# Differential attention: two softmax maps combined by two scalings and a plain add instead of one scaling and a fused multiply-add

## The edit

The combine is split by map. For the first map, as soon as its two exponentials are done (`sEXP` at 4s+2, where before the whole combine waited for 4s+4), the row sum is added up on one column, inverted, and the map is scaled in place. The same follows for the second map after its two exponentials, with one more operation that multiplies the inverse by -lam before the scaling in place. The two scaled maps are then added by `tensor_tensor`, where before one `scalar_tensor_tensor` multiplied the second map and added the first. Per step there are eight VectorE operations instead of five. The place of `combine` in VectorE's program is not changed. The same edit is made in both phases of the program; it is shown once.

```diff
+SMALL = 7
...
-                    ve.wait_ge(sEXP, 4 * s + 4)
-                    ve.tensor_tensor(ss[:, 2 * r:2 * r + 2], acc[:, a4:a4 + 4:2], acc[:, a4 + 1:a4 + 4:2],
-                                     OP.add).then_inc(sST, 1)
-                    ve.wait_ge(sST, 4 * s + 1)
-                    ve.reciprocal(rr[:, 2 * r:2 * r + 2], ss[:, 2 * r:2 * r + 2]).then_inc(sST, 1)
-                    ve.wait_ge(sST, 4 * s + 2)
-                    ve.tensor_scalar(gg[:, r:r + 1], rr[:, 2 * r + 1:2 * r + 2], neglam[:, h:h + 1], None,
-                                     OP.mult).then_inc(sST, 1)
-                    ve.tensor_scalar(pa_, pa_, rr[:, 2 * r:2 * r + 1], None, OP.mult).then_inc(sST, 1)
-                    ve.wait_ge(sST, 4 * s + 4)
-                    ve.scalar_tensor_tensor(pa_, pb_, gg[:, r:r + 1], pa_, OP.mult, OP.add).then_inc(sD, 1)
+                    for a, part in ((0, pa_), (1, pb_)):
+                        tot, inv = ss[:, 2 * r + a:2 * r + a + 1], rr[:, 2 * r + a:2 * r + a + 1]
+                        done = SMALL * s + 3 * a
+                        ve.wait_ge(sEXP, 4 * s + 2 + 2 * a)
+                        ve.tensor_tensor(tot, acc[:, a4 + 2 * a:a4 + 2 * a + 1],
+                                         acc[:, a4 + 2 * a + 1:a4 + 2 * a + 2], OP.add).then_inc(sST, 1)
+                        ve.wait_ge(sST, done + 1)
+                        ve.reciprocal(inv, tot).then_inc(sST, 1)
+                        ve.wait_ge(sST, done + 2)
+                        if a == 0:
+                            ve.tensor_scalar(part, part, inv, None, OP.mult).then_inc(sST, 1)
+                        else:
+                            ve.tensor_scalar(gg[:, r:r + 1], inv, neglam[:, h:h + 1], None,
+                                             OP.mult).then_inc(sST, 1)
+                            ve.wait_ge(sST, done + 3)
+                            ve.tensor_scalar(part, part, gg[:, r:r + 1], None, OP.mult).then_inc(sST, 1)
+                    ve.wait_ge(sST, SMALL * (s + 1))
+                    ve.tensor_tensor(pa_, pa_, pb_, OP.add).then_inc(sD, 1)
```

## The computation

```
attn1 = softmax(q1 @ k1.T / sqrt(128))          # per head, 2048 x 2048
attn2 = softmax(q2 @ k2.T / sqrt(128))
out   = (attn1 - lam[h] * attn2) @ v
x = layernorm(x + concat_heads(out) @ o_w.T)
q, s = int8 quantisation of x by token;  x = layernorm(x + (q @ weight.T) * s * w_scale + bias)
```

## The kernel as it stood

| | before |
|---|---|
| time, median of 3 runs | 2320.97 us (2317.73 to 2659.29) |
| profiled execution, own time | 2323.58 us |
| its span, slowest core (all cores) | 2322.0 us (2304.1 to 2322.0) |
| TensorE (PE) busy | 2229.1 us, 96% |
| VectorE (DVE) busy | 1454.0 us, 63% |
| ScalarE (ACT) busy | 1249.5 us, 54% |
| granted TensorE clock, mean | 0.983 of full |
| chain that ended last | PE 89%, DMA 5%, DVE 3% |

### One profiled run, no edit

The page is one execution under the profiler, slowest core; times in us unless marked ns, Lnnn a source line. Parts: engine busy times, 40 slices in busy tenths (PEclk is TensorE's granted clock), DMA queues, the critical chain, the costliest instruction groups (busy, mean ns, idle before and its releaser), DMA issues.

```text
span 2322.0 us, 32600 instructions; the slowest of 8 cores (2304.1 to 2322.0 us)
## 1 busy us (share of the span) xinstructions
PE 2229.1 (96%) x10240; PEld 1004.9 (43%) x10240; DVE 1454.0 (63%) x2245; ACT 1249.5 (54%) x2286; POOL 84.4 (4%) x157
## 2 busy tenths in 40 slices
PE   7799999999999999999999999999996979999995
PEld 3344444444444444444444444444442434444442
DVE  1166666666666666666666666666674747777777
ACT  0166666666666666666666666666774711111121
POOL 1000000000000000000000000000001010000000
PEclk9899999999999999999999999999997989999998
DMA  9866767676767766676677676756569973333322
GB/s 147 116 117 104 117 106 124 105 122 114 127 115 118 119 117 119 111 128 118 114 119 119 113 122 108 120 108 107 111 114 235 164 211 109 109 109 117 111 91 82
DMA packets 660550, 280.79 MB, mean 121 GB/s; under 512 B 635552, under 2 KB 638112, under 8 KB 655904
## 3 DMA queue, kind: packets, MB, share of 16 engines
q1 hardware_dynamic: 638352, 194.96, 43.5%
q0 software_dynamic: 22032, 83.76, 20.7%
HBM read 157.16 MB, written 33.42 MB: 82 GB/s over the span
## 4 chain that ended last, share of the span: by engine, by line
PE 89%; DMA 5%; DVE 3%; SPq 1%; issue 1%; ACT 0%; DVEq 0%; POOL 0%; ACTq 0%; POOLq 0%
PE psP L277 45%; PE psS L301 18%; PE psO L315 9%; PE psS L617 8%; PE psO L637 4%; PE psP L637 4%; DMA dt<-p 2%; PE psS L277 1%; SPq L240 1%; DMA vv<-vt 1%; DMA wr<-w 1%; PE psO L277 1%; DMA xw<-xT 1%; DMA osc<-ot 1%; DVE tf L804 0%
## 5 line engine op out<-in xcount | busy, mean ns | idle before, releaser
L398 ACT ACTIVATE p<-psS 128x1024 bf16<-128x1024 f32 x1024 | 1048.7, 1024 | 597.2 <-PE psS L301 567.3
L277 PE MATMUL psP<-xw,wr 128*128 128x512 bf16 x4896 | 1223.5, 380 | 29.6 <-DMA wr<-w 16.7
L277 PEld LDWEIGHTS psP<-xw,wr 128*128 128x128 bf16 x4896 | 479.9, 98 | 611.6 <-issue 37.7
L301 PE MATMUL psS<-qk 128*128 128x512 bf16 x2048 | 611.2, 380 | 24.3 <-ACT p L398 24.3
L427 DVE SCALAR_TENSOR_TENSOR p<-p,gg 128x2048 bf16<-128x2048 bf16 x245 | 576.2, 2352 | 25.8 <-DVE p L425 0.5
L411 DVE CAST qk<-psP 128x512 bf16<-128x512 f32 x245 | 168.8, 689 | 273.3 <-PE psP L277 273.3
L301 PEld LDWEIGHTS psS<-qk 128*128 128x128 bf16 x2048 | 200.3, 98 | 268.2 <-issue 28.7
L315 PE MATMUL psO<-dt,vv 128*128 128x512 bf16 x992 | 255.4, 380 | 0.0
L678 ACT ACTIVATE dump<-xr 128x1024 bf16<-128x1024 f32 (+1 forms) x70 | 68.8, 983 | 290.2 <-DVE xr L809 288.4
L398 ACT ACTIVATION_READ_ACCUMULATOR p<-psS 128x1 f32 x1024 | 199.2, 195 | 0.0
L425 DVE TENSOR_SCALAR p<-p,rr 128x2048 bf16<-128x2048 bf16 x245 | 182.4, 744 | 0.5 <-issue 0.5
(11 more groups left out here) (105 smaller groups left out, 894.8 us busy)
## 6 DMA issues: line engine op xcount, KB each, us to landing
wr<-wqkv POOLq DMA_DIRECT2D x75, 512.0 KB, 6.9
out<-xr SPq DMA_DIRECT2D x15, 1024.0 KB, 3.9
xr<-x SPq DMA_DIRECT2D x12, 1024.0 KB, 4.9
xw<-xT POOLq DMA_DIRECT2D x16, 512.0 KB, 7.3
wob<-wo POOLq DMA_DIRECT2D x16, 512.0 KB, 10.4
osc<-ot SPq DMA_DIRECT2D x63, 128.0 KB, 3.2
oc<-osc SPq DMA_DIRECT2D x12, 512.0 KB, 5.6
xw<-wob POOLq DMA_DIRECT2D x10, 512.0 KB, 12.0
```

The costliest lines, as they stand in the source:

```text
L277: mm = te.matmul(bank, wr[:, (i % WSLOTS) * 2048 + c * 128:(i % WSLOTS) * 2048 + (c + 1) * 128], xw[:, tb * 8192 + c * 512:tb * 8192 + (c ...
L301: mm = te.matmul(psS[k % 2][:, n * 512:(n + 1) * 512], q, qk[h % 2][:, k0:k0 + 512], start=True, stop=True)
L398: sc.activation(out, psS[k % 2][:], AF.Exp, scale=INV_SQRT_HD, accum_out=acc[:, (s % 4) * 4 + j:(s % 4) * 4 + j + 1]).then_inc(sEXP, 1)
```

## Forecast, written ahead of the run

TensorE was taken to set the pace in all 256 attention steps, with VectorE's work fitting within each; only the combine exposed at the end counted, so 2321 - 1 = 2320 us, range 2309 to 2332.

## Timing with the edit

The kernel needs nearly the same time, 0.29% less.

| | before | after |
|---|---|---|
| time, median | 2323.82 us (2317.73 to 2756.83, 13 runs) | 2316.36 us (2314.29 to 2739.65, 13 runs) |
| median of the undisturbed executions | 2321.4 us (9) | 2316.0 us (10) |
| ratio | | 0.9971, 95% interval 0.9961 to 0.998 |
| profiled execution, own time | 2323.58 us | 2318.37 us |
| span of the slowest core / mean of the 8 cores | 2322.0 / 2314.0 us | 2316.8 / 2310.5 us |

A small gain, 0.3%, inside the forecast range and well inside 2%.

The account below looks back on a forecast made before the run.

Parts of the forecast that it names:

- its one term: End of attention, before the last transpose and first quantisation: the combine is exposed once, -1.4 to +0.2 us.
- the forecast's one microsecond: The 1 us taken off 2321 us, for the combine exposed once at the end of attention.
- VectorE's work fits into a step: Attention steps: combine 3.1 to 4.7 us, with casts 4.0 to 5.6, plus 0.5 of gaps, against a 6.5 us step.
- The upper bound: The last add of a combine taking 2.35 us, like the fused operation; VectorE's work still fits the step.
- Nobody waits for a map during the stream: Attention stream: maps are consumed eight steps later; TensorE's waits on VectorE are one of 12.9 us, on a v cast.
- With the first map's half already done the latency falls from 3.86 to 2.4 to 4.0 us: Each attention step: latency from last exponential to finished map, 3.86 us before, 2.4 to 4.0 us after.
- Exposed once, at the end, for -1.4 to +0.2 us: Combine latency counts only at attention's end, before the last transpose and first quantisation: -1.4 to +0.2 us.
- The casts come late, 60 x 1 us, 2380 us: Strongest way to slower: add 2.35 us, projection banks free 1 us late in one step of four; slower's chance 0.04.
- The forecast's own sum: VectorE's operations and casts per attention step, 4.0 to 5.6 us plus 0.5 of gaps, fit 6.5 us even at upper bound.

## Review

### Why the prediction was right in the time and wrong in its one term

**The measured outcome in one sentence.** The change made the kernel 0.3% faster (2316.0 against 2321.4 us in the median of undisturbed executions, ratio 0.9971, 0.9961 to 0.998), because TensorE sets the pace in all but the last 20 steps of attention (6.5% of the span), whatever the combine does, and because some microseconds came back where the last head's transposes meet weight loads. The first is shown. Of the second the place is shown, the step from the change to the gain only read from the two traces.

**That the time lay in the range: partly luck.** The forecast was one microsecond less, 2320 us, with a range of 11 us to either side. The gain was 5.4 us on the slowest core and 2.5 us on the mean of the cores, and none of it came from where the forecast's one microsecond was to come from.

**VectorE's work fits into a step: right.** The forecast said that the operations of a combine take 3.1 to 4.7 us after the change, with the add between 0.74 and 2.35 us, against 3.63 before, and that TensorE would not notice. The add took 1.225 us and the sum is 3.57 us. The start of step 236 is at 1717.2 us before and 1717.4 us after. The upper bound was tried as well, in a form of the kernel in which plain copies stand for the transposes: with a last add of 2.29 us TensorE lost 1.2 us in 1600 of the stream.

The forecast had drawn on the Trainium skill, "VectorE: DVE Perf Modes", section "What auto-detection actually checks", by which a plain 16-bit add runs in a twofold mode. The trace agrees: 1225 ns for 2048 bf16 elements, where the fused operation took 2352 ns.

**Nobody waits for a map during the stream: right up to step 236.** The only wait on VectorE in the projections stayed one of 10 to 13 us on a cast of v, and it is the transpose of v that this cast waits for: with plain copies in place of the transposes the wait is gone. In the last 20 steps somebody does wait, as the failed step below says.

**"With the first map's half already done the latency falls from 3.86 to 2.4 to 4.0 us": half right.** The 3.86 us count from the start of the first sum; from the end of the last exponential it was 4.06 us. From there the finished map takes 3.13 us in two steps of four after the change. In the other two it takes 3.93 and 4.80 us, against 4.06 and 4.53. The reason is VectorE's program order, which the change leaves alone: where a cast ends later than the fourth exponential, the early half is not early, and eight operations in a row are 0.27 us longer than five.

**"Exposed once, at the end, for -1.4 to +0.2 us": the step that failed.** At that place, the map of step 255, the combine became longer, 4.60 us against 4.34, since VectorE is adding the residual just before. The forecast had looked for TensorE's waits on VectorE alone. TensorE's largest wait in the kernel before, 24.3 us in all and 16.8 at once on core 4, is on ScalarE in the last head, and ScalarE waits there for the transposes to take finished maps out of their buffers. The gain came from this passage: of 3.5 us on the mean of the cores of the two profiled executions, 1.9 in steps 236 to 247, 0.8 in steps 248 to 254, and 1.1 less the 0.3 of the longer combine around the last transpose. The 1.9 are about as large as their own uncertainty in one pair of executions, with cores between 81.6 and 92.4 us; the 0.8 are firmer, since seven cores of eight stand at 36.5 us after, the time of this stretch when nothing waits in it, and only two did before. Over all undisturbed cores on record the mean span fell by 2.5 us, from 2313.0 (188 spans) to 2310.5 us (88 spans), so that the pair overstates the gain by about 1 us. The slowest core, which is the time, fell from 2322.0 to 2316.8 us, more than the mean, since the cores now lie closer together.

**What makes this passage wait is the weight traffic: shown.** With plain copies in place of the transposes, half of them cut to 128-byte chunks, the changed kernel took 2302.5 us; with most of the weight loads around the start of the last head cut to a sixteenth it took 2281.8 us, steps 236 to 247 went from 88.0 to 66.4 us, and TensorE's longest wait there, 21 us, was gone. The combine was the same in both. For the kernel with transposes this was not run.

**Why the change gains there: in one stretch read from the traces, in the other open, in neither isolated.** For the 0.8 us of steps 248 to 254 the traces of all eight cores agree: the combine of step 248 is 0.93 us shorter, its transpose is issued 1.06 us ahead of a weight load instead of 0.00 to 0.14 us, and the issue holds SyncE's queue for 1.8 to 3.8 us instead of 5.1 to 9.2, so that the transposes of steps 249 and 250 are issued 0.2 us after their maps are finished, instead of 1.9 and 2.2 us. With plain copies in place of the transposes this stretch takes 36.5 us with either combine, and there is nothing to gain. For the 1.9 us of steps 236 to 247 nothing of the kind is seen: the combines of steps 241 to 243, around the long wait, became 0.3 us longer, and the issues of steps 240 to 242 took 33 us in both kernels. That a shorter combine always helps in such a passage is refuted: with plain copies the change gave 2298.5 against 2298.8 us although a wait of 15 to 17 us remained, and with half of the copies cut into 128-byte chunks it gave 2302.5 against 2300.4 us, with all of them cut 2305.1 against 2303.9 us. With half of them cut and the new combine in the last head alone, steps 236 to 247 took 87.0 us, between 84.9 with the old combine and 88.0 with the new one everywhere, while the mean span over all its executions was that of the old combine everywhere. So the effect is most likely a shift of when transfers meet, it takes either sign in these kernels, and a gain was seen only with the transposing DMAs. Which part of the change makes it, the early half or the plain add, was not tried with transposes and stays open.

**"The casts come late, 60 x 1 us, 2380 us": wrong in size and place.** With plain copies and a last add of 2.29 us the cost was 6 to 8 us of the slowest core and 3.7 us of the mean, of which 1.2 us arose in the stream and about 2.6 us in the last 20 steps, where those of the last head are shorter (5.2 us). The forecast's own sum, by which the slow add would cost nothing in the stream, was nearer but not exact either.

### What to carry to other kernels

An operation moved ahead on an in-order engine is early only if the engine is free then: look at what stands before it in program order, step by step: here two steps of four won 0.9 us and one lost 0.3 us in the stream, and in the last 20 steps thirteen lost and six won. Work off the critical path still sets when transfers are issued, so before calling it free, look at the stretch with the densest DMA traffic and at which transfers its end will meet; and look for waits not only on the engine that is changed but on whatever its output feeds. A difference of a few microseconds that comes from such a meeting is not a property of the change and may turn with the next edit.

### What the runs showed of the hardware

- A transposing DMA holds its issuing queue much longer than a copy of the same 512 KB: 1.93 us against 0.59 us in the median, at the same 4.5 us to landing. The two rows are the issues of the kernel before on core 4 and of the kernel with plain copies on core 6 (ns, shortest/median/longest):

```profile
L240 SPq DMA_TRANSPOSE dt<-p x256: 1317/1930/23539, 117.2 to 1862.1; - x128
```

```profile
L240 SPq DMA_DIRECT2D dt<-p x256: 593/594/15018, 104.0 to 1843.1; - x128
```

- Beside weight loads one issue of a transpose took up to 23.5 us, and that of step 248 took 5.1 to 9.2 us on the eight cores when a load was issued within 0.14 us of it, and 1.8 to 3.8 us when the load came 1.06 us later. The Trainium skill, "DMA: Bandwidth & Descriptors", section "Issuing engines are not separate DMA queues", says that DMAs of different issuing engines interleave on the same 16 engines; the run with the small weight loads agrees, with the wait on SyncE's copies falling from 22.5 to 2.1 us.
- The cores of one execution, with the same program and inputs of the same size, differed by up to 11 us in the twelve steps with that traffic (81.6 to 92.4 us), and by 1.3 us in the same steps of a kernel without most of it (65.6 to 66.9 us, plain copies).
- While TensorE waited there its granted clock was 0.87 between 1720 and 1800 us, and 1.00 in the same stretch when it was kept busy.
